# Selective-scan kernel: the third dt x product of each step from VectorE to GpSimd

**Profiler page.** One profiled execution on the slowest core, in us unless ns is written; L12 is line 12 of the kernel. 1 busy time (PEld: TensorE's weight loads), 2 busy tenths in 40 slices (PEclk: granted clock), 3 DMA queues, 4 the chain that ended last, 5 costly groups with the idle time before them and its releaser, 6 DMA issues. The chain is left out here.

```text
span 1409.0 us, 40931 instructions; the slowest of 8 cores (1388.3 to 1409.0 us)
## 1 busy us (share of the span) xinstructions
PE 1019.8 (72%) x17694; PEld 771.5 (55%) x17694; DVE 1162.7 (83%) x1009; ACT 954.4 (68%) x1375; POOL 1022.1 (73%) x356
## 2 busy tenths in 40 slices
PE   5983038777868878787978587887858887665675
PEld 2330037666757767576766466666646666423464
DVE  3970069999998989898999999999999999325677
ACT  2456038777967878696979688888968888532124
POOL 0000169989989999999999899999989999024204
PEclk9997559989988999898999899999998999865766
DMA  2139876546646484848476565758557570490001
GB/s 69 45 85 328 229 171 141 137 97 141 139 99 146 95 172 92 169 99 158 109 162 157 110 153 136 182 126 180 132 128 138 124 153 20 88 170 0 1 1 45
DMA packets 140698, 173.51 MB, mean 123 GB/s; under 512 B 98694, under 2 KB 108646, under 8 KB 139238
## 3 DMA queue, kind: packets, MB, share of 16 engines
q1 hardware_dynamic: 139654, 160.41, 51.6%
q10 hardware_dynamic: 864, 10.49, 2.3%
HBM read 135.71 MB, written 35.13 MB: 121 GB/s over the span
## 5 line engine op out<-in xcount | busy, mean ns | idle before, releaser
L679 POOL TENSOR_TENSOR u<-dtx,reps 128x2048 f32<-128x2048 f32 x192 | 878.6, 4593 | 54.9 <-DVE arena L734 44.7
L734 DVE TENSOR_TENSOR_SCAN arena<-dA,state,u 128x1024 f32<-128x1024 f32 x288 | 652.9, 2328 | 7.2 <-ACT dA L761 6.9
L812 PE MATMUL pT<-ident,arena 128*128 128x128 f32 x3072 | 490.3, 307 | 127.0 <-DVE arena L734 64.9
L761 ACT ACTIVATE dA<-dt,Aneg 128x1024 f32<-128x1024 f32 x384 | 433.1, 1128 | 155.5 <-DVE arena L734 129.3
L812 PEld LDWEIGHTS pT<-ident,arena 128*128 128x128 f32 x3072 | 411.8, 198 | 195.2 <-ACT hT L767 85.9
L767 ACT ACTIVATE hT<-pT 128x512 f32<-128x512 f32 x768 | 421.2, 599 | 83.9 <-PE pT L812 81.7
L825 PE MATMUL ybank<-hT,arena 128*32 128x64 f32 x12288 | 286.0, 232 | 147.5 <-ACT hT L767 106.9
L825 PEld LDWEIGHTS ybank<-hT,arena 128*32 128x32 f32 x12288 | 208.6, 115 | 214.5 <-ACT hT L767 140.2
L734 DVE TENSOR_TENSOR_SCAN arena<-dA,u 128x1024 f32<-128x1024 f32 x96 | 212.8, 2270 | 50.0 <-POOL u L679 47.6
L668 POOL TENSOR_TENSOR dtx<-dt,x 128x1024 f32<-128x1024 f32 x32 | 76.3, 2385 | 171.6 <-DMA x<-xs 171.6
L716 DVE TENSOR_TENSOR arena<-pmask,ccol 128x512 f32<-128x512 f32 x128 | 81.1, 675 | 22.9 <-PE ybank L825 22.8
(11 more groups left out here) (138 smaller groups left out, 623.1 us busy)
## 6 DMA issues: line engine op xcount, KB each, us to landing
reps<-rows SPq DMA_DIRECT2D x256, 256.0 KB, 6.7
dt<-dts SPq DMA_DIRECT2D x96, 256.0 KB, 5.1
x<-xs SPq DMA_DIRECT2D x96, 256.0 KB, 5.4
ytok<-yout SPq DMA_DIRECT2D x192, 64.0 KB, 3.6
dts<-arena ACTq DMA_DIRECT2D x4, 2048.0 KB, 26.5
yprev<-ytok SPq DMA_DIRECT2D x96, 64.0 KB, 3.7
xs<-p_by_rows SPq DMA_DIRECT2D x8, 384.0 KB, 3.0
xs<-arena SPq DMA_DIRECT2D x2, 1536.0 KB, 13.0
```

The costliest lines, as they stand in the source:

```text
L679: nc.gpsimd.tensor_tensor(u[:, P % UP, :, :], dtx2[:, X % 2, :].unsqueeze(1).broadcast_to([128, 2, SEG]), reps[:, rep_slot(step, j), :, :] ...
L734: nc.vector.tensor_tensor_scan(h[:, G % HQ, np, turn], dA[:, U % 2, turn], u[:, U // 2 % UP, U % 2, turn], state[:, col:col + 1] if step % ...
L761: nc.scalar.activation(dA[:, U % 2, :], dt2[:, X % DT_RING, :], ACT.Exp, scale=keep["Aneg"][:, col:col + 1]).then_inc(exp_done, 1)
L812: last = nc.tensor.transpose(pT[:, n % 2, m * 128:(m + 1) * 128], quad[:, 4 * b + m:NP * SEG:TB], keep["ident"][:, :])
```

**Starting point.**

| what | before |
|---|---|
| median of 3 runs | 1408.44 us (1407.76 to 1415.92) |
| the profiled execution: own time | 1410.82 us |
| its span on the slowest core | 1409.0 us |
| spans of the eight cores | 1388.3 to 1409.0 us |
| VectorE busy | 1162.7 us (83%) |
| GpSimd busy | 1022.1 us (73%) |
| TensorE matmul busy | 1019.8 us (72%) |
| ScalarE busy | 954.4 us (68%) |

**Reference program.**

```python
def step(hs, inp):
    xt, dt, Bt, Ct = inp
    dA = jnp.exp(dt[..., None] * As)
    hs = hs * dA + (dt * xt)[..., None] * Bt[:, :, None, :]
    y = jnp.einsum('bkdn,bkn->bkd', hs, Ct)
    return (hs, y)
h0 = jnp.zeros((b, K, d, n), xs.dtype)
_, ys = lax.scan(step, h0, (xs.transpose(3, 0, 1, 2), dts.transpose(3, 0, 1, 2), Bs.transpose(3, 0, 1, 2), Cs.transpose(3, 0, 1, 2)))
```

**Patch.** GpSimd makes `dtx` of every tile, at the same place in its order as that of the other two. VectorE's own `make_dtx` and its call are gone.

```diff
                 make_u(P)
                 if P % 2 == 0 and P >= 4:
                     keep_states(P // 2 - 2)
-                if j == 2 and X + 1 < TILES and (X + 1) % DB != 2:
+                if j == 2 and X + 1 < TILES:
                     make_dtx(X + 1)
 
         @block.vector
         def _(dve):
-            def make_dtx(X):
-                dve.wait_ge(dt_loaded[X % DT_RING], 32 * (X // DT_RING + 1))
-                dve.wait_ge(x_loaded[X % DT_RING], 32 * (X // DT_RING + 1))
-                dve.wait_ge(u_done, (X - 1) * 4)
-                nc.vector.tensor_tensor(dtx2[:, X % 2, :], dt2[:, X % DT_RING, :], x2[:, X % DT_RING, :], ALU.mult
-                                        ).then_inc(dtx_done[X % DB], 1)
-
...
                 if quad < NG and np < 2:
                     build_d(step, quad, 2 * np)
                     build_d(step, quad, 2 * np + 1)
-                if np == 1 and quad == 2:
-                    make_dtx(step * DB + 2)
```

**Outcome.** The edit saved 1.1% of the run time.

| what | before | after |
|---|---|---|
| median, first chip | 1409.37 us (4 runs) | 1395.01 us (1390.19 to 1399.18, 4 runs) |
| median, second chip | 1413.72 us (8 runs) | 1402.6 us (1394.38 to 1405.16, 5 runs) |
| span of the profiled execution, slowest core | 1409.0 us | 1388.4 us |
| VectorE busy | 1162.7 us (83%) | 1117.4 us (80%) |
| GpSimd busy | 1022.1 us (73%) | 1045.9 us (75%) |

The ratio is 0.9888 (95% interval 0.9843 to 0.9933) on the first chip and 0.9898 (0.9854 to 0.9942) on the second: about 1.1% faster, 11 to 14 us by the medians.

What follows compares the result with a forecast made beforehand. The scan stage's bound was to pass from VectorE to GpSimd at 62.3 us a step: 16 x 1.7 = 27 us at most, some 18 us with a third of the steps held by TensorE; 1408 - 18 = 1390 us, between 1376 and 1408.

Steps and rivals of the forecast that it cites:

- The step on GpSimd: Scan stage: GpSimd's step becomes 60.96 - 1.0 + 2.34 = 62.3 us and the bound passes to it from VectorE.
- the quick steps of before: Scan stage: steps of about 60 us get slower; those with a long product or a wait get quicker.
- The waiting inside VectorE's product: VectorE's 16 third products: 51.8 us, 3.24 us each against 1.25 us possible; about 32 us is waiting beside busy GpSimd.
- The size: Whole kernel: some 18 us less, 1408 to 1390 us; faster by over 1% 0.55, within 1% 0.36.
- a mean step of 64.0 us before: Scan stage: 62.3 us a step is 1.7 us less than the mean of 64.0 us; 27 us at most over 16 steps.
- a third of the steps: Scan stage: steps that TensorE sets at about 64 us stay as they are; at a third, some 18 us remain.
- The way to a slower kernel: Scan stage: GpSimd's 44.7 us of waits for scans add to 62.3 us steps; about 1425 us; slower by over 1% 0.09.

Runs made afterwards that it cites:

- first trace: The changed kernel against the kernel before, profiled on the first chip: median 1395.01 us against 1409.37 us, profiled span of the slowest core 1388.4 us.
- second trace: The changed kernel, nothing further changed, run and profiled once more on the second chip: 1402.6 us, 0.9898 of the kernel before.

**Why the prediction was right, and by which limits the gain was held.**

**The main cause.** Before, VectorE held most of the scan steps, and its third product dt x cost it far more than its work: 3.24 us in the mean on the slowest core, 2.69 us on all eight, where the work is 1.20 us. The rest was waiting for GpSimd, which was reading the same memory: with one of the product's two inputs in PSUM instead of SBUF, all 16 took 1.20 us and the kernel 1392 us against 1416 us, although the product was still VectorE's. The change takes that product off VectorE and puts 2.38 us on GpSimd, where nothing waits inside it (2.33 to 2.47 us on the slowest core). GpSimd then sets the steps: 14 of them took 62.27 us each in the mean, it waited 0.4 us for scans, and making the added product twice lengthened the scan stage by 40.6 us, 2.5 us for each. All of this is the first trace of the change; against the second, in which TensorE held some steps, the second product added 29.4 us.

**The step on GpSimd was right.** The prediction took an undisturbed GpSimd step of 60.96 us, subtracted the 1.0 us by which VectorE's product had stretched a state copy, and added one product of 2.34 us: 62.3 us. The trace shows 62.27 us, and 62.2 to 62.3 us on every core. So the quick steps of before, about 60 us, got slower and those of up to 71 us quicker, as forecast. With one input of VectorE's product in PSUM the copies did shrink, to 0.18 to 0.40 us.

**The waiting inside VectorE's product was right.** About 32 us were put down to it, from the slowest core; 16 x (3.24 - 1.20) = 33 us were measured there, and 24 us in the mean of the eight cores. A part came in four long products of 7 to 8 us on the slowest core; behind each, GpSimd stood idle for 5.73 us, because no scan had freed its ring.

The Trainium skill, page "SBUF — State Buffer", section "Who interferes with whom", says that a VectorE instruction with two inputs in SBUF contends with a GpSimd instruction that reads SBUF, and that one with at most one such input, outside the modes in which VectorE uses two ports, does not. This case agrees: 1.20 to 8.20 us with two, 1.19 to 1.25 us with one.

**The size was nearly right: 18 us were forecast, and 14 us came on one chip (1409.4 to 1395.0 us) and 11 us on the other (1413.7 to 1402.6 us).** Part of that is luck: two terms of the sum were off, in opposite directions.

- The sum begins with a mean step of 64.0 us before and 62.3 us after, so 27 us at most for 16 steps. The 64.0 us were read on the slowest core of one execution. The scan stage took 1010.5 to 1031.6 us on the eight cores, 1020.1 us in the mean; after, in the first trace, 1002.0 to 1005.4 us. That is 16 us in the mean of the cores and 26 us from slowest to slowest.
- The sum then took the 27 us down to 18, because a third of the steps, held by TensorE, would stay at about 64 us. TensorE is the right limit, but it holds no fixed share of the steps: the waits come and go between executions of the same kernel. In the first trace VectorE waited 0 to 0.8 us for it on every core. In the second, four cores waited 20 to 28 us for it, and their stage took 1021 us; the kernel's time is that of its slowest core, so in that execution this is where a part of the gain went.

What TensorE does there is seen in the traces, not tried by a run. All of VectorE's waits of over 1.5 us for it, 41 in the trace before (the one of 5.39 us, on which the prediction built this discount, among them), none in the first after and 27 in the second (eight cores, 260 to 1190 us), ended within 8 us after a stop of TensorE of over 2 us for which the profile names no cause, and these stops ended 0.9 to 1.8 us after a load of instructions. They add up to 0 to 24 us on a core in the first trace and to 69 to 78 us on those four cores in the second. The granted clock of the four was lower, too, 0.858 to 0.869 (a mean between TensorE's two levels, 1.2 and 2.4 GHz), against 0.881 to 0.892 in the first trace. But at 118 of the 121 stops in the second trace it was at the upper level just before; so the low clock did not begin them.

That TensorE is the next limit is shown by runs: without the third product on either engine the kernel took 1378 us instead of the 1358 us that GpSimd's step allows, and with half of TensorE's diagonal products left out as well it took 1357 us.

**The way to a slower kernel was not taken.** The 44.7 us for which GpSimd waited for scans did not come on top of its longer step; they fell to 0.4 us on the slowest core of the first trace after the change and 13.1 us on that of the second. They had been VectorE's lag, and VectorE now waits for GpSimd instead (40.2 us in the first trace).

**What to carry to other kernels.**

When two engines are both nearly full, look first for instructions whose shortest and longest durations differ by a lot at the same shape: 1.20 and 8.20 us here. The shortest is the work, the rest is a wait that shows in no list of waits. Then work out the step of the engine that is to take the work, from a stretch in which it never idles, and compare it with the mean step of all cores, not of the slowest one; an engine just behind the new bound (TensorE here) takes back part of the gain in the executions in which it stands still for a few microseconds at a time.

**What the runs showed of the hardware that was not expected.**

VectorE's product did not always get in when GpSimd's running instruction ended. In 12 of 16 cases on the slowest core it got in by then; in 4 (20 of 128 on all cores) GpSimd's next copy and `u`, whose records begin after that of the product, went first, and the product ran only when GpSimd had to stop and ended 7 to 8 us after its record begins. The Trainium skill, on the same page and in the same section, says that issue order decides who blocks; by the starts in this trace that held in 12 cases and not in 4, and what tells them apart was not found.

TensorE stopped for 2 to 7 us at a time in the midst of its matmuls, and each stop of over 2 us ended 0.9 to 1.8 us after a 16 KB load on the instruction queue; no list of waits names that load.

Cores that run the same program got different mean clocks in the same execution (0.858 to 0.880 in the second trace of the change), and those with the lower clock had the longer scan stage, 1021 against 1008 to 1011 us. They also had the longer stops of TensorE; the clock was at its upper level when these began.
